# Normalisations, small scalings and sums with epsilon on VectorE as operations with two tensors

## The chip, the cores and the metric

One core of a Trainium2 chip runs the kernel. The metric is the device time of one execution in microseconds (us); less is better. The engines are TensorE (PE; its weight loads are PEld), VectorE (DVE), ScalarE (ACT), GpSimd (POOL) and SyncE (SP), which issues the DMAs. SBUF is the on-chip memory that all of them reach; PSUM holds what TensorE writes.

## The reference, cut to what matters

Two transformer blocks on x of 32 x 256 x 256 (batch, tokens, features), with a context of 77 tokens for each batch entry:

```
h1 = _ln(x, ln1_g, ln1_b)                     # 16 heads of 16, self attention
x  = _attn(h1, h1, a1_...) + x
h2 = _ln(x, ln2_g, ln2_b)                     # 16 heads, attention to the 77 context tokens
x  = _attn(h2, context, a2_...) + x
h3 = _ln(x, ln3_g, ln3_b)
a, g = split(h3 @ ff_w1 + ff_b1)
x  = a * gelu(g) @ ff_w2 + ff_b2 + x
# second block
x  = x + _mha(_layernorm(x, g1, beta1), _layernorm(context, g1, beta1), ...)   # 8 heads of 32
U  = (_layernorm(x, g2, beta2) @ W_in.T + b_in) @ Bmat
s  = silu(s @ A.T) + u_t                      # a scan over the 256 tokens
out = x + states @ Cmat + mod
```

`_ln` is (x - mean) * rsqrt(var + 1e-5) * g + b. In `_attn` the queries, keys, values and probabilities are rounded to steps of a quantiser: the probabilities are exp(...) / sum / step, rounded and held to at most 255. So the program has five layer norms over x, one over the context, and three softmaxes whose sums are inverted and scaled.

## The kernel before, in words

The 32 batch entries are taken in 16 pairs. A pair has 512 tokens, which lie as four tiles of 128 tokens (partitions) x 256 features. Each pair goes through the stages n (first norm and projections), a (self attention, second norm), x (context attention), b (third norm, feed-forward), c (fourth norm), y (second block's attention) and d (fifth norm, called `l` in the names of tiles, and the drive of the scan). The stages of different pairs overlap: in each round every engine walks through a list written out by hand (`PE_ORDER`, `ACT_ORDER`, `DVE_ORDER`, `POOL_ORDER`, lines 67 to 128), in which each step belongs to a pair at its own lead. `run` (line 371) unrolls the first and last rounds and loops over the ones between. Engines wait for one another through semaphores alone, and each engine takes its own list strictly in order. After the rounds comes the scan, one TensorE product and one ScalarE SiLU for each of 256 steps, and the final sums.

The steps that the change touches are all on VectorE:

- `normed` (L751 to 757): four instructions for each norm of a pair, one for each tile, `xn <- (xr - mean) * rstd`, 128 x 256 in f32. The tiles are `xnA` (norms a and b) and `xnB` (norms n, c and l). Mean and rstd are columns of one value per partition, given as scalars. TensorE then turns the four tiles (L1096), and GpSimd adds a bias row to `xr` in place (L486), which has to wait for the norm of that tile.
- `mean_var` (L749): `ve <- var + EPS`, 128 x 4; GpSimd raises it to -0.5 (L479).
- `a_context_mean` and `a_context_norm` (L917, L924): the same for the context, 77 partitions.
- `a_max` (L875 to 881): the maximum over a group of four heads from PSUM (L878), and then `biA <- nmA * scale`, 128 x 4, which ScalarE's exponentials (L640) take as their bias.
- `a_factor` (L883 to 888): `rcA <- 1 / smA`, then `rA <- max(rcA * inv_step, 0)`, 128 x 4, which GpSimd's scaling of the probabilities (L527, four instructions of 128 x 256 for each group) waits for.
- `x_factor` (L947 to 954): the same with 128 x 8 for the context attention (`r`), before GpSimd's L543.

GpSimd works on SBUF alone. Its large instructions are L527, L543, L551, L566, L536, L559 and L486; all of them read and write SBUF. It runs beside VectorE throughout the rounds.

Of the kernel before, what the change touches and what calls it, by code (L numbers as in the profile page):

```python
# [8 lines left out]
ALU = mybir.AluOpType  # L9
# [3 lines left out]
P = 128  # L13
B, T, D = 32, 256, 256
M = 77
PAIRS = B // 2
NT = 2 * T // P
# [6 lines left out]
EPS = 1e-5  # L24
ROUND = 1.5 * 2.0 ** 23
SHIFT = 1024.0
RING = 4
HEADS = 4
# [12 lines left out]
DQ1, DK1, DV1, DW1, DQ2, DK2, DV2, DW2 = range(8)  # L41
# [184 lines left out]
def build(nc, x, ctx, pp, wsq, w1, w2, win, bmat, cols, rows, steps, cc, aa, wprog, consts, out):  # L226
    with ExitStack() as stack:
        def sb(name, shape, dt=F32):
            return stack.enter_context(nc.sbuf_tensor(name, shape, dt))

        def done(name, per):
            return Done(stack.enter_context(nc.semaphore(name)), per)
# [18 lines left out]
        inv_step = sb("inv_step", [P, 8])  # L251
        scale12 = sb("scale12", [P, 2])
        ostep12 = sb("ostep12", [P, 2])
        round_s = sb("round_s", [P, 1])
        minus_half = sb("minus_half", [P, NT])
        ones = sb("ones", [P, 1])
        wdrive = sb("wdrive", [P, NC, S])
        bdrive = sb("bdrive", [S, 1])
# [4 lines left out]
        xr = sb("xr", [P, RING, NT, D])  # L263
# [9 lines left out]
        st_s, mv_s, ve_s, rs_s = ({ln: sb(f"{what}_{ln}", [P, NT] + shape) for ln in "nabcl"}  # L273
                                  for what, shape in (("st", [6]), ("mv", [2]), ("ve", []), ("rs", [])))
# [8 lines left out]
        nmA, biA, smA, rcA, rA = (sb(n, [P, GROUPS, HEADS]) for n in ("nmA", "biA", "smA", "rcA", "rA"))  # L283
        mx2, sm2, rc2, r2 = (sb(n, [P, CELLS, 8]) for n in ("mx2", "sm2", "rc2", "r2"))
# [13 lines left out]
        cx = sb("cx", [M, 2, D])  # L298
        cst, cmv = sb("cst", [M, 2, 6]), sb("cmv", [M, 2, 2])
        cve, crs = sb("cve", [M, 2]), sb("crs", [M, 2])  # L300
        cn = sb("cn", [M, 2, D])
# [18 lines left out]
        setup_dve, setup_pe = done("setup_dve", 0), done("setup_pe", 0)  # L320
# [6 lines left out]
        st, mv, ve, rs, xn = ({ln: done(f"{ln}_{what}", per) for ln in "nabcl"} for what, per in (  # L327
            ("stats", NT), ("mean_var", NT), ("var_eps", 1), ("rstd", 1), ("normed", NT)))
        xb = {ln: done(f"{ln}_bias_added", NT) for ln in "nabc"}
        c_st, c_mv, c_ve, c_rs, c_n = (done(n, p) for n, p in (  # L330
            ("ctx_stats", 2), ("ctx_mean_var", 2), ("ctx_var_eps", 1), ("ctx_rstd", 1), ("ctx_normed", 2)))

        a_c, a_pq = done("a_clipped", N_PROJECTIONS), done("a_quantised", N_INTS)
        a_s, a_mx, a_bi, a_e, a_rc, a_r, a_q, a_t, a_pt, a_av = (done(n, p) for n, p in (
            ("a_scores", GROUPS), ("a_max", GROUPS), ("a_bias", GROUPS), ("a_exp", HEADS * GROUPS),
            ("a_recip", GROUPS), ("a_factor", GROUPS), ("a_probs", HEADS * GROUPS), ("a_probs_turned", GROUPS),
            ("a_probs_T", GROUPS), ("a_attended", GROUPS)))
        x_s, x_mx, x_d, x_e, x_sm, x_rc, x_r, x_pm, x_pq, x_t, x_pt, x_av = (done(n, CELLS) for n in (
            "x_scores", "x_max", "x_shifted", "x_exp", "x_sum", "x_recip", "x_factor", "x_scaled", "x_probs",
            "x_probs_turned", "x_probs_T", "x_attended"))  # L340
# [6 lines left out]
        e_in, e_p, e_f, e_out = (done(n, p) for n, p in (  # L347
            ("end_x_loaded", 16), ("end_product", 2), ("end_sum", 2), ("end_stored", 16)))
        N_WEIGHT_DMAS, N_SMALL_DMAS = 8, 8
        N_MEMSETS, SETUP = 5, 19  # L350

        xv = x.rearrange("(i b) (h p) d -> i p (b h) d", b=2, p=P)
        outv = out.rearrange("(i b) (h p) d -> i p (b h) d", b=2, p=P)
# [3 lines left out]
        def settle(engine):  # L357

            engine.nop(nofuse=True)

        def known(j):

            return isinstance(j, int)
# [111 lines left out]
        def _(pool):  # L475
# [92 lines left out]
            pool.memset(vA[:], 0.0).then_inc(setup_dve.sem, 1)  # L568
            pool.memset(v2[:], 0.0).then_inc(setup_dve.sem, 1)
            pool.memset(minus_half[:], -0.5).then_inc(setup_dve.sem, 1)  # L570
            pool.memset(ones[:], 1.0).then_inc(setup_dve.sem, 1)
            pool.memset(round_s[:], ROUND).then_inc(setup_dve.sem, 1)
            pool.wait_ge(small_in.sem, 16 * N_SMALL_DMAS)
# [7 lines left out]
        def _(act):  # L581
# [70 lines left out]
            def a_context_turn_out(j, _):  # L652
                if not (known(j) and j == 0):
                    G.wait_full(act, [("a_project", 6, j - 1), ("a_project", 7, j - 1)], settle)
                act.wait_ge(*G.full("a_context_turn", 0, j))
                act.activation(cxT[:].rearrange("p c m -> p (c m)"), bankG[:, G.bank["a_context_turn", 0], 0:4 * M],
                               ACT.Identity).then_inc(G.read("a_context_turn", 0, j)[0], 1)
# [10 lines left out]
            def b_context_out(j, _):  # L668
                if not (known(j) and j == 0):
                    G.wait_full(act, [("b_key3", 0, j - 1), ("b_value3", 0, j - 1)], settle)  # L670
                act.wait_ge(*G.full("b_context", 0, j))
                for c in range(NC):
                    ins = act.activation(cnT[:, c], bankG[:, G.bank["b_context", 0], c * 2 * M:(c + 1) * 2 * M],
                                         ACT.Identity, bias=cols_s[:, BETA1 + c:BETA1 + c + 1],
                                         scale=cols_s[:, G1 + c:G1 + c + 1])
                ins.then_inc(G.read("b_context", 0, j)[0], 1)
# [60 lines left out]
        def _(dve):  # L737
# [5 lines left out]
            def mean_var(ln, j):  # L743
                dve.wait_ge(*st[ln].at(j, NT - 1))
                settle(dve)
                for t in range(NT):
                    dve.bn_aggr(mv_s[ln][:, t], st_s[ln][:, t]).then_inc(mv[ln].sem, 1)
                dve.wait_ge(*mv[ln].at(j, NT - 1))
                dve.tensor_scalar(ve_s[ln][:], mv_s[ln][:, :, 1], EPS, None, ALU.add).then_inc(ve[ln].sem, 1)  # L749

            def normed(ln, xn_s, j, h):  # L751

                if h == 0:
                    dve.wait_ge(*rs[ln].at(j))
                for t in (2 * h, 2 * h + 1):
                    dve.tensor_scalar(xn_s[:, t], xr[:, j % RING, t], mv_s[ln][:, t, 0:1], rs_s[ln][:, t:t + 1],  # L756
                                      ALU.subtract, ALU.mult).then_inc(xn[ln].sem, 1)

            def n_stats(j, h):
                if h == 0:  # L760
# [4 lines left out]
            def n_mean(j, _):  # L765
                mean_var("n", j)
# [13 lines left out]
            def a_mean(j, _):  # L780
                mean_var("a", j)
# [10 lines left out]
            def b_mean(j, _):  # L792
                mean_var("b", j)
# [81 lines left out]
            def a_max(i, g):  # L875
                half = 2 * (g % 2)
                dve.wait_ge(*a_s.at(i, g))
                dve.tensor_reduce(nmA[:, g], bankS[:, half:half + 2].rearrange("p n (h m) -> p (n h) m", h=2), AX,  # L878
                                  ALU.max, negate=True).then_inc(a_mx.sem, 1)
                dve.wait_ge(*a_mx.at(i, g))  # L880
                dve.tensor_scalar(biA[:, g], nmA[:, g], scale12[:, 0:1], None, ALU.mult).then_inc(a_bi.sem, 1)  # L881

            def a_factor(i, g):  # L883
                dve.wait_ge(*a_e.at(i, HEADS * g + HEADS - 1))
                dve.reciprocal(rcA[:, g], smA[:, g]).then_inc(a_rc.sem, 1)
                dve.wait_ge(*a_rc.at(i, g))
                dve.tensor_scalar(rA[:, g], rcA[:, g], inv_step[:, DW1:DW1 + 1], 0.0,  # L887
                                  ALU.mult, ALU.max).then_inc(a_r.sem, 1)

            def a_probs_T(i, g):  # L890
                dve.wait_ge(*a_t.at(i, g))
# [19 lines left out]
            def a_context_mean(i, _):  # L911
                dve.wait_ge(*c_st.at(i, 1))
                settle(dve)
                for b in range(2):
                    dve.bn_aggr(cmv[:, b], cst[:, b]).then_inc(c_mv.sem, 1)
                dve.wait_ge(*c_mv.at(i, 1))
                dve.tensor_scalar(cve[:], cmv[:, :, 1], EPS, None, ALU.add).then_inc(c_ve.sem, 1)  # L917

            def a_context_norm(i, _):
                dve.wait_ge(*c_rs.at(i))  # L920
                if not (known(i) and i == 0):
                    dve.wait_ge(*G.full("b_context", 0, i - 1))
                for b in range(2):
                    dve.tensor_scalar(cn[:, b], cx[:, b], cmv[:, b, 0:1], crs[:, b:b + 1],  # L924
                                      ALU.subtract, ALU.mult).then_inc(c_n.sem, 1)

            def shifted(mx, n, slot, half, shifted_done, max_done, ready, j):

# [18 lines left out]
            def x_factor(i, v):  # L947
                dve.wait_ge(*x_e.at(i, v))
                dve.tensor_reduce(sm2[:, v], p2[:, v % 3], AX, ALU.add).then_inc(x_sm.sem, 1)
                dve.wait_ge(*x_sm.at(i, v))  # L950
                dve.reciprocal(rc2[:, v], sm2[:, v]).then_inc(x_rc.sem, 1)
                dve.wait_ge(*x_rc.at(i, v))
                dve.tensor_scalar(r2[:, v], rc2[:, v], inv_step[:, DW2:DW2 + 1], 0.0,  # L953
                                  ALU.mult, ALU.max).then_inc(x_r.sem, 1)

            def x_probs_T(i, v):
                dve.wait_ge(*x_t.at(i, v))
# [510 lines left out]
```

## Time and profile before

| | before |
|---|---|
| median of 3 runs | 2571.39 us (2568.0 to 2579.33) |
| the profiled execution | 2578.2 us, span from first to last instruction 2576.4 us |
| busy share of the span | PE 89%, DVE 75%, ACT 59%, POOL 46% |
| mean granted TensorE clock | 0.936 of full speed |
| self-attention scaling on POOL, L527 | 1024 instructions, 499.2 us |
| normalisation on DVE, L756 | 320 instructions, 164.56 us busy |
| `rA` L887, `biA` L881, `r` L953 on DVE | 71.64, 65.60 and 30.84 us busy |

A busy share says how long an engine worked, not that it set the pace. The chain of work that ended last is the list of pieces, each of which started when the one before it ended; only time on it moves the end. "issue" in it is time in which an engine waited for nothing that the profile shows. An instruction on VectorE overlaps the next one at its end, so its duration is longer than the distance to the next start; the busy time of a group counts overlapped time once.

### The profile page before, as it was taken

The numbers are of one execution on the slowest core, as the hardware profiler recorded it, in microseconds if no ns is written. First come the engines' busy times: TensorE is split into PE (matmuls) and PEld (weight loads), VectorE is DVE, ScalarE is ACT, GpSimd is POOL, SyncE is SP. The second block draws the span as 40 slices with busy tenths as digits, with TensorE's granted clock in tenths as the row PEclk, the third lists the DMA queues.
The fourth block names the chain that finished last, engine by engine and source line by source line (L and its number), as shares of the span: only waits on it lengthen the run. The fifth ranks groups of instructions, "written<-read, shape, count | busy, mean of one in ns | idle before, by whom it ended". The sixth has DMA issues, their size and how long they took to land.

```text
span 2576.4 us, 48953 instructions
## 1 busy us (share of the span) xinstructions
PE 2294.0 (89%) x14939; PEld 1370.9 (53%) x14939; DVE 1937.7 (75%) x4500; ACT 1532.3 (59%) x3577; POOL 1177.4 (46%) x1833
## 2 busy tenths in 40 slices
PE   4768999999999898989898999999999989878997
PEld 3434555555555555555555555555555555544554
DVE  3696989898888888888988888888888888331012
ACT  2455576767575767667675757575757575422320
POOL 1554555546463645454555555464636464200000
PEclk9678999999999898999999999999999999987996
DMA  5000000000000000000000000000000000000034
GB/s 166 1 3 1 4 1 20 1 20 2 6 16 5 18 1 21 1 21 1 21 1 21 1 21 2 21 2 6 16 5 18 1 12 1 9 9 17 13 95 147
DMA packets 45658, 48.18 MB, mean 19 GB/s; under 512 B 5067, under 2 KB 44971, under 8 KB 45099
## 3 DMA queue, kind: packets, MB, share of 16 engines
q1 hardware_dynamic: 45355, 44.46, 5.5%
q8 instruction: 151, 2.47, 0.4%
q14 instruction: 152, 1.25, 0.2%
HBM read 27.68 MB, written 16.78 MB: 17 GB/s over the span
## 4 chain that ended last, share of the span: by engine, by line
PE 46%; DVE 25%; issue 15%; POOL 8%; ACT 4%; SPq 1%; DVEq 1%; DMA 0%; POOLq 0%; ACTq 0%
PE bankG L1277 12%; PE bankG L1074 7%; DVE nmA L878 6%; PE bankG L1087 4%; PE bankT L1402 3%; DVE xnA L756 3%; PE bankT L1163 3%; PE bankS L1418 3%; POOL pq_s L527 2%; PE bankG L1069 2%; ACT p_s L640 2%; PE bankG L1300 2%; DVE xnB L756 2%; DVE pt_s L896 2%; PE bankG L1412 2%
## 5 line engine op out<-in xcount | busy, mean ns | idle before, releaser
L527 POOL TENSOR_SCALAR pq_s<-p_s,rA 128x256 f16<-128x256 f32 x1024 | 499.2, 488 | 338.5 <-DVE rA L887 252.2
L640 ACT ACTIVATE p_s<-bankS,biA,scale 128x256 f32<-128x256 f32 x1024 | 563.9, 567 | 122.7 <-DVE biA L881 113.1
L1277 PE MATMUL bankG<-hB,w_s 128*128 128x512 f32 x1024 | 497.8, 612 | 2.3 <-DVE gates L982 0.6
L878 DVE TENSOR_REDUCE nmA<-bankS 128x4 f32<-128x1024 f32 x256 | 311.4, 1217 | 30.6 <-PE bankS L1150 29.6
L543 POOL TENSOR_TENSOR pm<-p_s,r 128x616 f32<-128x616 f32 x128 | 157.7, 1232 | 312.9 <-DVE r L953 308.6
L1277 PEld LDWEIGHTS bankG<-hB,w_s 128*128 128x128 f32 x1024 | 178.1, 191 | 165.1 <-issue 138.1
L1300 PE MATMUL bankG<-w_s,gates 128*128 128x256 f32 x1024 | 255.7, 398 | 0.8 <-DVE v L975 0.8
L1163 PE MATMUL bankT<-ident,pq_s 128*128 128x128 f16 x2048 | 176.4, 236 | 60.5 <-DVE pt_s L896 36.8
L896 DVE TENSOR_SCALAR pt_s<-bankT 128x1024 bf16<-128x1024 f16 x256 | 175.0, 684 | 67.4 <-PE bankT L1163 48.9
L1300 PEld LDWEIGHTS bankG<-w_s,gates 128*128 128x128 f32 x1024 | 192.4, 196 | 42.8 <-issue 17.9
L640 ACT ACTIVATION_READ_ACCUMULATOR p_s<-bankS,biA,scale 128x1 f32 x1024 | 212.6, 208 | 0.0
L623 ACT ACTIVATE rawA<-bankG,round_s,inv_step 128x512 f32<-128x512 f32 (+2 forms) x160 | 121.4, 759 | 148.6 <-PE bankG L1074 70.2
L1163 PEld LDWEIGHTS bankT<-ident,pq_s 128*128 128x128 f16 x2048 | 134.2, 105 | 121.8 <-POOL pq_s L527 51.2
L1074 PE MATMUL bankG<-hA,wsq_s 128*128 128x512 f32 x384 | 186.9, 625 | 2.8 <-ACT hA L585 2.8
L486 POOL TENSOR_TENSOR xr<-xr,rows_s 128x256 f32 (+1 forms) x256 | 187.1, 743 | 4.2 <-DVE xnB L756 1.9
L931 DVE TENSOR_REDUCE mx<-bankS 128x8 f32<-128x616 f32 x192 | 152.0, 791 | 35.3 <-PE bankS L1323 26.2
L1063 DVE TENSOR_TENSOR xr<-bankG,xr 128x256 f32 x64 | 25.8, 423 | 200.0 <-PE bankG L1413 195.5
L934 DVE TENSOR_TENSOR p_s<-bankS,mx 128x308 f32<-128x308 f32 x384 | 165.9, 474 | 6.6
L1087 PE MATMUL bankG<-wsq_s,oTA 128*128 128x256 f32 x512 | 157.3, 435 | 9.5 <-ACT hC L585 7.0
L566 POOL TENSOR_TENSOR p_s<-p_s,rc 128x616 f32<-128x616 f32 x64 | 80.8, 1262 | 182.8 <-DVE rc L1007 182.8
L1150 PE MATMUL bankS<-kA,qA 32*128 32x512 bf16 x512 | 100.5, 414 | 48.4 <-ACT p_s L640 28.6
L691 ACT ACTIVATE gates<-bankG,cols_s 128x512 f32<-128x512 f32 x128 | 88.0, 687 | 93.0 <-PE bankG L1277 92.1
(154 smaller groups left out, 4352.4 us busy)
## 6 DMA issues: line engine op xcount, KB each, us to landing
xr<-in_x SPq DMA_DIRECT2D x16, 512.0 KB, 3.9
out<-xr SPq DMA_DIRECT2D x16, 512.0 KB, 2.9
xr<-out SPq DMA_DIRECT2D x32, 256.0 KB, 2.7
out<-xr SPq DMA_DIRECT2D x32, 256.0 KB, 2.2
wsq_s<-in_wsq SPq DMA_DIRECT2D x4, 768.0 KB, 9.5
cx<-in_ctx SPq DMA_DIRECT2D x16, 154.0 KB
w_s<-in_w SPq DMA_DIRECT2D x1, 2048.0 KB, 13.3
w_s<-in_w SPq DMA_DIRECT2D x1, 1024.0 KB, 13.7
```

The costliest lines, as they stand in the source:

```text
L486: pool.tensor_tensor(xi, xi, rows_s[:, row], ALU.add).then_inc(xb[ln].sem, 1)
L527: pool.tensor_scalar(pq1[:, g % 2, h], p1[:, g % 3, h], rA[:, g, h:h + 1], SHIFT, ALU.mult, ALU.add).then_inc(a_q.sem, 1)
L543: pool.tensor_tensor(pm2[:], p2[:, v % 3], r2[:, v].unsqueeze(2).to_broadcast([P, 8, M]), ALU.mult).then_inc(x_pm.sem, 1)
L640: act.activation(p1[:, g % 3, h], bankS[:, 2 * (g % 2) + h // 2, h % 2 * T:(h % 2 + 1) * T], ACT.Exp, bias=biA[:, g, h:h + 1], scale=scale ...
L878: dve.tensor_reduce(nmA[:, g], bankS[:, half:half + 2].rearrange("p n (h m) -> p (n h) m", h=2), AX, ALU.max, negate=True).then_inc(a_mx.s ...
L896: dve.tensor_scalar(pt_s[:, g % 2], bankT16, -SHIFT, 255.0, ALU.add, ALU.min).then_inc(a_pt.sem, 1)
L934: ins = dve.tensor_tensor(p2[:, slot, 4 * e:4 * e + 4], banks[:, e], mx[:, n, 4 * e:4 * e + 4].unsqueeze(2).to_broadcast([P, 4, M]), ALU.s ...
L1074: mm = pe.matmul(bank[:, 0:n], wsq_s[:, w, s, c * P:(c + 1) * P], h[:, s, 0:n], start=(s == 0), stop=(s == NC - 1))
L1087: mm = pe.matmul(bankG[:, G.bank[name, t], 0:D], oT[:, s * P:(s + 1) * P], wsq_s[:, w, s, :], start=(s == 0), stop=(s == NC - 1))
L1163: mm = pe.transpose(bankT16[:, at:at + P], pq1[:, g % 2, h, s * P:(s + 1) * P], ident16[:])
L1277: mm = pe.matmul(bankG[:, G.bank[name, f]], w1_s[:, s, at:at + P], hB[:, s, :], start=(s == 0), stop=(s == NC - 1))
L1300: mm = pe.matmul(bank[:, t * D:(t + 1) * D], gates[:, f, (2 * h + t) * P:(2 * h + t + 1) * P], w2_s[:, f, :], start=(f == 0 and t == 0), s ...
```

## The change

Each of the tensor_scalar instructions above, in which one tensor in SBUF meets a constant or one value per partition, becomes an instruction with two tensors in SBUF. The column of one value per partition is read as a tensor whose elements repeat (`to_broadcast`). The normalisation keeps the mean as a scalar and takes rstd as the second tensor. EPS comes from a new tile `eps_s`, filled once by GpSimd. The max with 0 after the two scalings falls away. No instruction changes its place on any engine, and no wait is added or taken away; the line numbers behind the first added line move by 1 to 5.

```diff
+        eps_s = sb("eps_s", [P, NT])
...
+            pool.memset(eps_s[:], EPS).then_inc(setup_dve.sem, 1)
...
-                dve.tensor_scalar(ve_s[ln][:], mv_s[ln][:, :, 1], EPS, None, ALU.add).then_inc(ve[ln].sem, 1)
+                dve.tensor_tensor(ve_s[ln][:], mv_s[ln][:, :, 1], eps_s[:], ALU.add).then_inc(ve[ln].sem, 1)
...
                 for t in (2 * h, 2 * h + 1):
-                    dve.tensor_scalar(xn_s[:, t], xr[:, j % RING, t], mv_s[ln][:, t, 0:1], rs_s[ln][:, t:t + 1],
-                                      ALU.subtract, ALU.mult).then_inc(xn[ln].sem, 1)
+                    dve.scalar_tensor_tensor(out=xn_s[:, t], in0=xr[:, j % RING, t], scalar=mv_s[ln][:, t, 0:1],
+                                             in1=rs_s[ln][:, t:t + 1].to_broadcast([P, D]),
+                                             op0=ALU.subtract, op1=ALU.mult).then_inc(xn[ln].sem, 1)
...
-                dve.tensor_scalar(biA[:, g], nmA[:, g], scale12[:, 0:1], None, ALU.mult).then_inc(a_bi.sem, 1)
+                dve.tensor_tensor(biA[:, g], nmA[:, g], scale12[:, 0:1].to_broadcast([P, HEADS]),
+                                  ALU.mult).then_inc(a_bi.sem, 1)
...
-                dve.tensor_scalar(rA[:, g], rcA[:, g], inv_step[:, DW1:DW1 + 1], 0.0,
-                                  ALU.mult, ALU.max).then_inc(a_r.sem, 1)
+                dve.tensor_tensor(rA[:, g], rcA[:, g], inv_step[:, DW1:DW1 + 1].to_broadcast([P, HEADS]),
+                                  ALU.mult).then_inc(a_r.sem, 1)
```

`cve` (L917) is changed as `ve`, `cn` (L924) as the normalisation of x, and `r` (L953) as `rA`.

## Rows read from the trace of the kernel before

**Rows 1.** Busy time of each engine in seven rounds of the loop and at the end.

```profile
core 0: us, PE busy (x) PEld busy (x) DVE busy (x) ACT busy (x) POOL busy (x), PEclk, DMA share, GB/s
...
1038.80:1995.80 957.00, 881.59 (x6077) 534.97 (x6076) 834.76 (x1933) 651.34 (x1457) 514.82 (x799) 0.97 0.04 11
...
2217.00:2576.00 359.00, 312.87 (x1453) 169.73 (x1451) 68.53 (x162) 93.19 (x318) 21.23 (x25) 0.87 0.17 50
```

**Rows 2.** The chain that ended last, share of the span by engine and line (page).

```profile
PE 46%; DVE 25%; issue 15%; POOL 8%; ACT 4%; SPq 1%; DVEq 1%; DMA 0%; POOLq 0%; ACTq 0%
PE bankG L1277 12%; PE bankG L1074 7%; DVE nmA L878 6%; PE bankG L1087 4%; PE bankT L1402 3%; DVE xnA L756 3%; PE bankT L1163 3%; PE bankS L1418 3%; POOL pq_s L527 2%; PE bankG L1069 2%; ACT p_s L640 2%; PE bankG L1300 2%; DVE xnB L756 2%; DVE pt_s L896 2%; PE bankG L1412 2%
```

**Rows 3.** Pieces of that chain in self attention: start us, us, what.

```profile
1134.66 0.05 DVE biA L881
1134.71 0.11 issue
...
1135.02 0.03 DVE rA L887
```

**Rows 4.** Line L756, normalisation: duration ns min/median/max, first and last start.

```profile
L756 DVE TENSOR_SCALAR xnB<-xr,mv_n,rs_n x64: 397/407/814, 29.6 to 2011.4; 128x256 f32 x44, 128x256 f32<-128x256 f32 x20
L756 DVE TENSOR_SCALAR xnA<-xr,mv_a,rs_a x64: 400/800/1303, 114.3 to 2138.1; 128x256 f32 x44, 128x256 f32<-128x256 f32 x20
...
L756 DVE TENSOR_SCALAR xnB<-xr,mv_c,rs_c x64: 394/489/815, 330.4 to 2300.7; 128x256 f32 x44, 128x256 f32<-128x256 f32 x20
```

**Rows 5.** Timeline of DVE, second norm of one pair: start us, us, instruction.

```profile
1182.65 0.74 DVE L756 TENSOR_SCALAR xnA<-xr,mv_a,rs_a 128x256 f32 x1 [0.27 <-POOL rs_a L479]
...
1183.32 1.30 DVE L756 TENSOR_SCALAR xnA<-xr,mv_a,rs_a 128x256 f32 x1
```

**Rows 6.** Timeline of POOL at the same time.

```profile
1182.52 0.73 POOL L486 TENSOR_TENSOR xr<-xr,rows_s 128x256 f32 x1
1183.20 1.27 POOL L566 TENSOR_TENSOR p_s<-p_s,rc 128x616 f32<-128x616 f32 x1
```

**Rows 7.** Other DVE lines of 256 and 512 elements: duration ns min/median/max.

```profile
L741 DVE BATCH_NORM_STATS2 st_n<-xr x64: 401/410/429, 26.3 to 1964.2; 128x6 f32 x44, 128x6 f32<-128x256 f32 x20
...
L969 DVE TENSOR_TENSOR xr<-bankG,xr x64: 396/415/426, 157.4 to 2190.3; 128x256 f32 x44, 128x256 f32<-128x256 f32 x20
...
L982 DVE SCALAR_TENSOR_TENSOR gates<-bankG,cols_s,gates x128: 733/744/752, 221.2 to 2275.2; 128x512 f32<-128x512 f32 x128
...
L990 DVE TENSOR_TENSOR xr<-bankG,xr x32: 667/675/692, 304.4 to 2295.8; 128x512 f32 x22, 128x512 f32<-128x512 f32 x10
```

**Rows 8.** Small DVE lines: duration ns min/median/max.

```profile
L887 DVE TENSOR_SCALAR rA<-rcA,inv_step x256: 228/229/641, 55.4 to 2121.2; 128x4 f32<-128x4 f32 x128
...
L881 DVE TENSOR_SCALAR biA<-nmA,scale x256: 229/229/747, 52.5 to 2114.6; 128x4 f32<-128x4 f32 x128
...
L953 DVE TENSOR_SCALAR r<-rc,inv_step x128: 230/231/652, 133.7 to 2182.4; 128x8 f32<-128x8 f32 x128
...
L749 DVE TENSOR_SCALAR ve_a<-mv_a x16: 170/170/171, 113.0 to 2134.1; 128x4 f32<-128x4 f32 x16
...
L1029 DVE TENSOR_TENSOR ostep<-step_s x2: 159/160/160, 12.3 to 12.8; 128x1 f32<-128x1 f32 x2
```

**Rows 9.** Busy time of L756 in the span, then of L881 in 31 us.

```profile
0.00:2576.40 2576.40, 164.56 (x320) 0.94 0.06 19
...
1117.00:1148.00 31.00, 2.36 (x9) 1.00 0.11 36
```

**Rows 10.** Groups of DVE by line: count | busy us, mean ns | idle before.

```profile
L887 DVE TENSOR_SCALAR rA<-rcA,inv_step 128x4 f32<-128x4 f32 x256 | 71.6, 280 | 9.0
L881 DVE TENSOR_SCALAR biA<-nmA,scale 128x4 f32<-128x4 f32 x256 | 65.6, 256 | 9.1
```

**Rows 11.** POOL's L527: duration ns; then its busy us and mean ns.

```profile
L527 POOL TENSOR_SCALAR pq_s<-p_s,rA x1024: 478/479/646, 55.8 to 2123.3; 128x256 f16<-128x256 f32 x171
...
L527 POOL TENSOR_SCALAR pq_s<-p_s,rA 128x256 f16<-128x256 f32 x1024 | 499.2, 488 | 338.5 <-DVE rA L887 252.2 <-PE bankT L1163 7.5
```

More of the change, by code:

```diff
@@ L349, in build @@
         N_WEIGHT_DMAS, N_SMALL_DMAS = 8, 8
-        N_MEMSETS, SETUP = 5, 19
+        N_MEMSETS, SETUP = 6, 19
         xv = x.rearrange("(i b) (h p) d -> i p (b h) d", b=2, p=P)
@@ L916, in a_context_mean @@
                 dve.wait_ge(*c_mv.at(i, 1))
-                dve.tensor_scalar(cve[:], cmv[:, :, 1], EPS, None, ALU.add).then_inc(c_ve.sem, 1)
+                dve.tensor_tensor(cve[:], cmv[:, :, 1], eps_s[0:M, 0:2], ALU.add).then_inc(c_ve.sem, 1)
             def a_context_norm(i, _):
@@ L923, in a_context_norm @@
                 for b in range(2):
-                    dve.tensor_scalar(cn[:, b], cx[:, b], cmv[:, b, 0:1], crs[:, b:b + 1],
-                                      ALU.subtract, ALU.mult).then_inc(c_n.sem, 1)
+                    dve.scalar_tensor_tensor(out=cn[:, b], in0=cx[:, b], scalar=cmv[:, b, 0:1],
+                                             in1=crs[:, b:b + 1].to_broadcast([M, D]),
+                                             op0=ALU.subtract, op1=ALU.mult).then_inc(c_n.sem, 1)
             def shifted(mx, n, slot, half, shifted_done, max_done, ready, j):
@@ L952, in x_factor @@
                 dve.wait_ge(*x_rc.at(i, v))
-                dve.tensor_scalar(r2[:, v], rc2[:, v], inv_step[:, DW2:DW2 + 1], 0.0,
-                                  ALU.mult, ALU.max).then_inc(x_r.sem, 1)
+                dve.tensor_tensor(r2[:, v], rc2[:, v], inv_step[:, DW2:DW2 + 1].to_broadcast([P, 8]),
+                                  ALU.mult).then_inc(x_r.sem, 1)
             def x_probs_T(i, v):
```

## The prediction

> **What bounds the kernel now.** I read the busy time by stage first. In the seven rounds between 1038.8 and 1995.8 us TensorE is busy for 881.59 of 957.00 us and VectorE for 834.76 [rows 1]: both are near full, so shares alone don't say which sets the pace. In the last 359 us, the scan, VectorE is busy for 68.53 us [rows 1], and nothing that the change touches runs there except the last norms. So the change acts on some 2200 us. The chain of work that ended last says more: TensorE holds 46% of it and VectorE 25%, POOL 8% [rows 2]. The engines take turns in each round, and an instruction of VectorE counts only where the chain passes through it. The normalisations are conspicuous there: xnA has 3% of the span and xnB 2% [rows 2]. Of 2576.4 us that is about 126 us, and the line's busy time is 164.56 us [rows 9], so about 77% of it lies on the path. rA, biA and r have no entry in that list, whose last entries are 2%.
>
> **What a normalisation costs now.** Left alone it takes 397 to 407 ns (norm n); norm a has a median of 800 ns and a maximum of 1303, norm c 489 [rows 4]. The timeline shows why. The second instruction of a norm a starts at 1183.32 and ends at 1184.62 [rows 5], while POOL's L566 runs from 1183.20 to 1184.47 [rows 6]; the first ends at 1183.39, POOL's L486 at 1183.25. Each finishes about 0.15 us after the POOL instruction that was under way. It waits for POOL and then streams its 256 values. Instructions that read one tensor from SBUF and take about one value a cycle do not wait: bn_stats on the same xr stays within 401 to 429 ns, tensor_tensor with one input in PSUM within 396 to 426, scalar_tensor_tensor with one input in PSUM within 733 to 752 [rows 7]. What sets the waiting lines apart is that they work from SBUF alone and faster: from 256 to 512 values a tensor_tensor grows by 675 - 415 = 260 ns [rows 7], and 400 ns for 256 values with two scalars leaves room for about half of that. They draw two SBUF values in the time of one.
>
> **The wider normalisation.** Same op as L982, but with both tensors in SBUF. L982 takes 744 ns for 512 values; less 260 for half of them gives 484 ns, against about 400 now, so +84 ns where POOL is idle. Where it waits, the tail behind POOL's end grows from streaming at the double rate, about 130 ns, to 260: +130 ns, and POOL's next instruction, queued behind that, is as much later. No row shows a two-tensor instruction with both inputs in SBUF beside a busy POOL. The bounds: it waits as the present one does (rows 4 and 5), or never, like L982 and L969 (rows 7). The new instruction takes two values from SBUF in a cycle, one from each tensor; in that it is nearest to L756, and I take that it waits.
>
> The trace thus prices a wait only for single-tensor instructions. The Trainium skill (SBUF — State Buffer, Who interferes with whom) says that a VectorE instruction with two SBUF inputs, too, contends with a GpSimd instruction that reads SBUF; no run here shows it yet. By that rule the sum below stands; without it the first rival does.
>
> By the medians nearly all 64 of norm a wait, about half of norms b and c, some of l, none of n: I take 160 of 320. The mean price is (84 + 130) / 2 = 107 ns; 77% of 320 are 246 on the path: **+26 us**. If the path's share were all or only half, +34 or +17. The 32 instructions of the context norm (L924) become wider by the same 84 ns, 2.7 us in all; they stand in no entry of the chain, VectorE's work for other pairs runs around them, and I take 0; uncovered, +2.7.
>
> **The small ones.** rA, biA and r take 229 to 231 ns when undisturbed, ve_a with a constant in place of the column 170, and the two-tensor product in the setup 160 [rows 8]. So a column costs about 60 ns, and the two-tensor form saves about 64 (taking 165 for 4 values). The bounds are 0, if repeating the column costs what fetching it did, and 71 (231 - 160). Those that wait for POOL end with POOL either way; I let 20% of them save nothing. How many lie on the path: 9 of the 16 biA of a round fall between 1117 and 1148 us [rows 9], the stretch in which the chain goes through VectorE, and the pieces at 1134.66 (with 0.11 us of issue behind it) and 1135.02 show how it passes through both biA and rA [rows 3]. Half of 512, times 64 ns, times 0.8: -13 us; of the 128 r, which come where TensorE leads, a third: -2.5 us. Together **-15.5 us**; with nothing saved 0, with all of them on the path -33.
>
> **The rest.** ve and cve go from 170 to about 165 ns: 96 x 5 ns, nothing; when they wait they go on waiting, and the cover is the other norms' work. The memset is one instruction in the setup beside DMAs. POOL itself: L527 has a mean of 488 ns against 479 undisturbed, up to 646 [rows 11], so 1024 x 9 = 9 us are delays by VectorE, about 160 ns each, some 57 of them. Each grows by 130: 7.5 us, of which a third on the path, **+2.5 us**; bounds 0 and +7.5.
>
> The sum is +26 - 15.5 + 2.5 = **+13 us**. The profiled execution took 2578.2 us, 6.8 above the median of the runs; put on the median it gives 2571.4 + 13 = **2584 us**, 0.5% more. About 0.5% (12.9 us) is what a measurement of this kernel can tell from no change, so this forecast lies on that bound.
>
> **Rivals.** *Two-tensor instructions do not wait for POOL.* For it speak the flat lines of rows 7, one of them the same operation. Then every normalisation costs its undisturbed step, 484 ns less the overlap of some 80 with the next, about 400 against 164.56 / 320 = 514 ns now: 114 ns off, on 246 of them -28 us; the small ones lose their waits as well: rA has a mean of 280 ns and biA of 256 [rows 10] against 229, 256 x (51 + 27) ns = 20 us, half of it on the path, -10 on top of -15.5. Sum -54, and since other engines take the path over in part, I expect -40: 2531 us. It decides as soon as norm a, now 800 ns, comes under 500. Against it: L982 draws only one of its tensors from SBUF. The Trainium skill (Perfetto Trace Analysis, Optimizing Scalar/DVE Operations) names the two-port VectorE operation as the one that holds the port shared with GpSimd; read so, this rival holds.
>
> *POOL gets in first.* The ready times of VectorE and POOL are within a few hundredths of a microsecond of each other at many norms. If the new form asks for its data later, POOL's four L527 go ahead and each lost race costs a whole 0.48 us; with 50 of them on the path +24 more, 2608 us. For it: norm c's median shows that such races already go both ways. Against it: with one scalar fewer to fetch it should ask earlier.
>
> *The price of width stays hidden and the small savings count in full.* Then 2571 - 10 = 2561 or less; against it, a longer instruction on the path always shows. *The change does not do what it says*: the engine may serve a repeated column like a scalar. Then 2571 us.
>
> **How the numbers follow.** Forecast 0.60: the sum lies on the bound, so 0.30 slower, 0.26 same, 0.04 faster. No wait 0.27: 0.23 faster, 0.04 same. POOL first 0.07: all slower. The last two 0.06: 0.05 same, 0.01 faster. Together faster 0.28, same 0.35, slower 0.37. With every term at its end at once the forecast would reach from 2571.4 + 17 - 33 = 2555 to 2571.4 + 34 + 2.7 + 7.5 = 2616; as the ends hardly meet, its own range is 2562 to 2606. The range for 8 in 10 reaches on to the first rival's time with a little below it, and to the second's: 2528 to 2608 us.
>
> **What would show it.** Right: norm n at 480 to 490 ns throughout, norm a with a median above 850, biA and rA at about 165 with their slow ones still ending with POOL, POOL's L527 at a mean of 490 to 497 ns, its slowest near 780. Wrong: norms flat at 480 with POOL busy (first rival); small instructions still at 229 (nothing saved); POOL's idle time before L527 grown by tens of us with norms unchanged (second rival).

## The result and the profile after

The changed kernel takes 2598.84 us (median of 6 runs, 2588.93 to 2601.35) against 2572.8 us before (6 runs). The ratio is 1.0090, 95% interval 1.0073 to 1.0107: 0.9% slower, some 23 to 26 us. The forecast was +13 us, 2584 us; the time lies inside the range of 2528 to 2608 us and on the slower side, but the step is about twice the one that was forecast. The page of the profiled execution of the changed kernel, busy time and chain:

```profile
span 2595.4 us, 48937 instructions
...
PE 2284.2 (88%) x14922; PEld 1369.2 (53%) x14939; DVE 1949.0 (75%) x4500; ACT 1531.6 (59%) x3577; POOL 1193.6 (46%) x1834
...
PE 48%; DVE 25%; issue 14%; POOL 7%; ACT 3%; DMA 1%; DVEq 1%; POOLq 0%; SPq 0%; ACTq 0%
PE bankG L1282 12%; PE bankG L1079 7%; DVE nmA L881 5%; PE bankG L1092 5%; DVE xnA L758 4%; PE bankT L1407 3%; DVE xnB L758 3%; POOL pq_s L528 3%; PE bankG L1074 3%; PE bankS L1423 3%; PE bankT L1168 2%; PE bankG L1305 2%; PE bankG L1086 2%; PE bankT L1253 2%; DVE clipA L849 1%
```

The shares hardly moved. On the chain, xnA went from 3% to 4% and xnB from 2% to 3% [rows 2], rounded to whole per cents. The normalisation (now L758) in the changed kernel, duration ns min/median/max:

```profile
L758 DVE SCALAR_TENSOR_TENSOR xnB<-xr,mv_n,rs_n x64: 467/477/947, 30.1 to 2026.2; 128x256 f32<-128x256 f32 x64
L758 DVE SCALAR_TENSOR_TENSOR xnA<-xr,mv_a,rs_a x64: 472/930/1433, 110.6 to 2154.2; 128x256 f32<-128x256 f32 x64
L758 DVE SCALAR_TENSOR_TENSOR xnA<-xr,mv_b,rs_b x64: 469/696/947, 183.7 to 2215.7; 128x256 f32<-128x256 f32 x64
L758 DVE SCALAR_TENSOR_TENSOR xnB<-xr,mv_c,rs_c x64: 472/619/944, 326.6 to 2316.4; 128x256 f32<-128x256 f32 x64
L758 DVE SCALAR_TENSOR_TENSOR xnB<-xr,mv_l,rs_l x64: 472/611/878, 430.0 to 2366.0; 128x256 f32<-128x256 f32 x64
```

Norm n, beside an idle GpSimd, went from 407 to 477 ns, norm a from a median of 800 to 930, norm c from 489 to 619 [rows 4]. All are wider, and they still wait. Norms b and l of the kernel before, in the same view as [rows 4], were at 485 and 412, where the new ones are at 696 and 611:

```profile
L756 DVE TENSOR_SCALAR xnA<-xr,mv_b,rs_b x64: 395/485/936, 188.1 to 2201.0; 128x256 f32 x44, 128x256 f32<-128x256 f32 x20
...
L756 DVE TENSOR_SCALAR xnB<-xr,mv_l,rs_l x64: 394/412/742, 433.0 to 2347.6; 128x256 f32 x44, 128x256 f32<-128x256 f32 x20
```

The timeline of the same norm a in the changed kernel, VectorE and then GpSimd:

```profile
1186.16 0.88 DVE L758 SCALAR_TENSOR_TENSOR xnA<-xr,mv_a,rs_a 128x256 f32<-128x256 f32 x1 [0.26 <-POOL rs_a L480]
...
1186.96 1.43 DVE L758 SCALAR_TENSOR_TENSOR xnA<-xr,mv_a,rs_a 128x256 f32<-128x256 f32 x1
...
1188.32 0.92 DVE L758 SCALAR_TENSOR_TENSOR xnA<-xr,mv_a,rs_a 128x256 f32<-128x256 f32 x1
```

```profile
1186.03 0.72 POOL L487 TENSOR_TENSOR xr<-xr,rows_s 128x256 f32 x1
1186.71 1.40 POOL L567 TENSOR_TENSOR p_s<-p_s,rc 128x616 f32<-128x616 f32 x1
1188.07 0.88 POOL L537 TENSOR_TENSOR k<-k2i,const_s 128x308 bf16<-128x308 bf16 x1
```

GpSimd's L487 ends at 1186.75 and VectorE's first instruction at 1187.04; L567 ends at 1188.11, the second instruction at 1188.39. The tail behind GpSimd is 0.28 to 0.29 us, 0.15 before [rows 5, 6]. And L567 behind a normalisation takes 1.40 us, 1.27 before [rows 6]. The small instructions, and GpSimd's L528, in the changed kernel:

```profile
L884 DVE TENSOR_TENSOR biA<-nmA,scale x256: 161/163/478, 51.9 to 2130.3; 128x4 f32<-128x4 f32 x128
...
L891 DVE TENSOR_TENSOR rA<-rcA,inv_step x256: 161/164/624, 54.7 to 2137.0; 128x4 f32<-128x4 f32 x128
...
L528 POOL TENSOR_SCALAR pq_s<-p_s,rA x1024: 478/479/773, 55.1 to 2139.0; 128x256 f16<-128x256 f32 x171
```

Their medians dropped from 229 to 163 and 164 ns [rows 8], and some still wait for several hundred. GpSimd's slowest L528 is 773 ns instead of 646 [rows 11]. The same line among the groups of the changed kernel, busy us, mean ns and idle us before it:

```profile
L528 POOL TENSOR_SCALAR pq_s<-p_s,rA 128x256 f16<-128x256 f32 x1024 | 504.8, 493 | 337.0 <-DVE rA L891 251.1 <-PE bankT L1168 8.1
```

Its mean rose by 5 ns, and its idle time is what it was [rows 11].

### The profile page after: what moved, and what is told of

Its sections match the earlier page's. It is cut to its first block, busy times and chain, and to the rows that moved or that the text cites. A ratio compares the mean times of both kernels' runs of the same rounds, so it can differ in the third digit from the quotient of the medians.

```text
span 2595.4 us, 48937 instructions
## 1 busy us (share of the span) xinstructions
PE 2284.2 (88%) x14922; PEld 1369.2 (53%) x14939; DVE 1949.0 (75%) x4500; ACT 1531.6 (59%) x3577; POOL 1193.6 (46%) x1834
## 4 chain that ended last, share of the span: by engine, by line
PE 48%; DVE 25%; issue 14%; POOL 7%; ACT 3%; DMA 1%; DVEq 1%; POOLq 0%; SPq 0%; ACTq 0%
PE bankG L1282 12%; PE bankG L1079 7%; DVE nmA L881 5%; PE bankG L1092 5%; DVE xnA L758 4%; PE bankT L1407 3%; DVE xnB L758 3%; POOL pq_s L528 3%; PE bankG L1074 3%; PE bankS L1423 3%; PE bankT L1168 2%; PE bankG L1305 2%; PE bankG L1086 2%; PE bankT L1253 2%; DVE clipA L849 1%
## 5 line engine op out<-in xcount | busy, mean ns | idle before, releaser
L528 POOL TENSOR_SCALAR pq_s<-p_s,rA 128x256 f16<-128x256 f32 x1024 | 504.8, 493 | 337.0 <-DVE rA L891 251.1
L881 DVE TENSOR_REDUCE nmA<-bankS 128x4 f32<-128x1024 f32 x256 | 311.9, 1218 | 30.2 <-PE bankS L1155 29.5
L487 POOL TENSOR_TENSOR xr<-xr,rows_s 128x256 f32 (+1 forms) x256 | 193.1, 766 | 4.8 <-DVE xnB L758 2.1
L567 POOL TENSOR_TENSOR p_s<-p_s,rc 128x616 f32<-128x616 f32 x64 | 82.6, 1291 | 188.7 <-DVE rc L1012 188.7
```

Source lines behind the costliest of these rows:

```text
L487: pool.tensor_tensor(xi, xi, rows_s[:, row], ALU.add).then_inc(xb[ln].sem, 1)
L528: pool.tensor_scalar(pq1[:, g % 2, h], p1[:, g % 3, h], rA[:, g, h:h + 1], SHIFT, ALU.mult, ALU.add).then_inc(a_q.sem, 1)
```

## The experiments

All are built from the kernel before unless said otherwise, with four to twelve runs each. Changes in us are the ratio less 1, times 2572.

| run | edit | median us | ratio, 95% interval | change us |
|---|---|---|---|---|
| changed kernel | all | 2598.84 | 1.0090 (1.0073 to 1.0107) | +23 |
| e1_norms | normalisations alone | 2612.88 | 1.0155 (1.0141 to 1.0169) | +40 |
| e2_small | biA, rA, r alone | 2565.53 | 0.9969 (0.9956 to 0.9981) | -8 |
| e3_norms_ab | norms a, b alone | 2598.25 | 1.0094 (1.0079 to 1.0109) | +24 |
| e4_norms_cl | norms c, l alone | 2584.82 | 1.0047 (1.0033 to 1.0062) | +12 |
| e5_hold_a | GpSimd held in norm a | 2560.45 | 0.9955 (0.9937 to 0.9973) | -12 |
| e6_after_hold_a | changed kernel, same hold | 2585.13 | 1.0035 (1.0023 to 1.0047) | +9 |
| e7_small_hold_a | small ones, same hold | 2544.86 | 0.9879 (0.9863 to 0.9894) | -31 |
| e8_small_eps | small ones, sums with epsilon | 2562.69 | 0.9949 (0.9936 to 0.9961) | -13 |
| e9_dve_delay | one added reciprocal per norm | 2602.69 | 1.0119 (1.0095 to 1.0143) | +31 |
| e10_small_eps_hold_ac | as e8, GpSimd held in norms a, c | 2530.67 | 0.9843 (0.9816 to 0.9869) | -40 |
| e11_dve_delay2 | two added reciprocals per norm | 2621.53 | 1.0195 (1.0177 to 1.0212) | +50 |
| e12_after_hold_ac | changed kernel, held in a, c | 2573.34 | 1.0007 (0.9992 to 1.0022) | +2 |

**The parts of the change apart.** The forecast was a difference of a large loss and a smaller gain, so each was run by itself, and the loss again in two halves.

```diff
 e1:  normed and a_context_norm as in the changed kernel, all else as before
 e2:  biA, rA and r as in the changed kernel, all else as before
 e3:  normed: scalar_tensor_tensor if ln in 'ab', else tensor_scalar as before
 e4:  the same with 'cl'
```

> The kernel before with the normalisations alone (L756 and L924) in the two-tensor form; the small scalings and the sums with epsilon stay tensor_scalar. Theory 1 (the width and the waits were priced too low): VectorE's busy time of L756 grew by 39 us with the whole change, and nearly all of that lies on the path, so about +40 us over before, and the small ones give some 15 back in the whole change. Theory 2 (the small ones save nothing, the normalisations cost what was forecast): +26 us, as the whole change. Theory 3 (the small ones, done earlier, shift POOL so that more normalisations wait): norm b's median stays near 570 ns in place of 696, and the time is under +26 us.

> The kernel before with biA, rA and r alone in the two-tensor form; normalisations and sums with epsilon as before. Theory 1: undisturbed 163 ns in place of 229, and about -15 us. Theory 2: the same durations, but 0 us, within 5. Theory 3: 0 us or more, with norms b, c and l waiting longer than before though they are unchanged.

> The kernel before with norms a and b alone in the two-tensor form (xnA). Theory 1: their busy time grew by 8.4 and 12.9 us in the whole change, all of it on the path: +21 us. Theory 2: two fifths of +26, about +11 to +15 us. Theory 3: b's median near 570 ns, +10 us or less.

> The kernel before with norms c and l alone in the two-tensor form (most of xnB). Theory 1: busy time grew by 6.1 and 7.1 us in the whole change: +13 us. Theory 2: +8 us. Theory 3: c and l keep their medians of 489 and 412 plus 80 ns, +5 us.

Measured: +40, -8, +24 and +12 us. Theory 1 holds for the normalisations in e1, e3 and e4; theory 2 falls with e1. The normalisation in e1, busy us of L756 in the whole execution and the durations of norms b and l:

```profile
0.00:2620.00 2620.00, 199.34 (x320) 0.94 0.06 18
```

```profile
L756 DVE SCALAR_TENSOR_TENSOR xnA<-xr,mv_b,rs_b x64: 467/695/947, 185.5 to 2227.1; 128x256 f32<-128x256 f32 x64
...
L756 DVE SCALAR_TENSOR_TENSOR xnB<-xr,mv_l,rs_l x64: 472/480/877, 434.2 to 2375.1; 128x256 f32<-128x256 f32 x64
```

Busy time grew from 164.56 [rows 9] to 199.34 us, 34.8 us or 109 ns for each of the 320, and the kernel by 40. Norm b's median is 695 without the small ones, as long as with them, so theory 3 falls for b. For norm l theory 3 holds: its median is 480 in e1 and 611 in the changed kernel, where the whole line (L758) is busy for 203.69 us, 4.35 more than in e1. The two halves give 24 + 12 = 36 of the 40; norm n and the context norm are left for the rest. GpSimd lost time as well in e1: it was busy for 1201.6 us, 24 more than the 1177.4 before.

The small ones alone give half of what theory 1 expected. Unchanged norm b has become slower in e2, a median of 644 against 485 before; L756's busy time, from a second view, rose to 167.80 us:

```profile
L756 DVE TENSOR_SCALAR xnA<-xr,mv_b,rs_b x64: 394/644/820, 185.2 to 2179.0; 128x256 f32 x44, 128x256 f32<-128x256 f32 x20
...
L756 DVE TENSOR_SCALAR xnB<-xr,mv_c,rs_c x64: 394/487/816, 322.0 to 2279.6; 128x256 f32 x44, 128x256 f32<-128x256 f32 x20
```

```profile
0.00:2620.00 2620.00, 167.80 (x320) 0.95 0.06 18
```

So there theory 3 has a grain of truth, 3 us of it. VectorE's busy time as a whole fell in e2 from 1937.7 to 1910.3 us, 27 us for 8 us of the kernel's time. In company the small ones seem to be worth more: 0.9955 - 0.9879 = 20 us beside the hold below. Beside the new normalisations it is 1.0155 - 1.0090 = 17 us, by the intervals 11 to 22, with the sums with epsilon, which e1 leaves as they were.

**Is it GpSimd that the normalisations wait for?** GpSimd is made to stand still while VectorE works through norm a; nothing else changes. The edit of e5, e6 and e7 (e10 and e12 have 'ac' in place of 'a'):

```diff
                 pool.tensor_tensor(rs_s[ln][:], ve_s[ln][:], minus_half[:], ALU.pow).then_inc(rs[ln].sem, 1)
+                if ln in 'a':
+                    pool.wait_ge(*xn[ln].at(j, NT - 1))
```

> The kernel before, with GpSimd waiting, after it has given norm a its rstd, until VectorE has finished the four normalisations of norm a. If their 800 to 1300 ns are waits for GpSimd's instructions, norm a falls to 400 to 410 ns for each, some 30 us less busy time of L756, and GpSimd's next steps start some 1.4 us later in each round; the time falls by 5 to 25 us. If the long durations have another cause (the tiles of norm a, TensorE, memory), they stay, and the time rises by up to 20 us.

> The changed kernel with the same hold of GpSimd during norm a. If the two-tensor form waits for GpSimd as the old form did, norm a falls from a median of 930 to 475 ns, and the price of the change for norm a shrinks to its width, about 70 ns each. The time falls by 10 to 35 us against the changed kernel. If the two-tensor form is merely slow beside a busy GpSimd for another reason, the median stays over 600.

> The kernel before with biA, rA and r in the two-tensor form (which alone gave -8 us) and the hold of GpSimd during norm a. If the gains are separate: the sum of both, -8 us and what the hold alone gives. If the hold and the small ones compete for the same slack: the larger of the two.

Norm a in e5 (old form) and in e6 (two-tensor form):

```profile
L758 DVE TENSOR_SCALAR xnA<-xr,mv_a,rs_a x64: 404/408/416, 111.2 to 2115.5; 128x256 f32 x44, 128x256 f32<-128x256 f32 x20
```

```profile
L760 DVE SCALAR_TENSOR_TENSOR xnA<-xr,mv_a,rs_a x64: 477/480/486, 112.3 to 2141.7; 128x256 f32<-128x256 f32 x64
```

With GpSimd still, the median of 800 becomes 408 and that of 930 becomes 480, each with a spread of some 10 ns. That shows it for both forms: the excess is waiting for GpSimd, and the two-tensor form waits as the old one did. What is left between them, 72 ns, is the width. The times follow: -12 us on the kernel before and 1.0090 - 1.0035 = 14 us on the changed one. The hold and the small ones together (e7) give -31 us, more than the -20 of the two alone.

**The sums with epsilon.**

> The kernel before with the small ones and the sums with epsilon in the two-tensor form, normalisations as before. 96 instructions of 170 ns become some 5 to 10 ns shorter: less than 1 us against the small ones alone, so about -8 us against the kernel before.

The edit is that of the changed kernel for `ve` and `cve`. Measured -13 us (-16 to -10 by the interval) against -8 (-11 to -5) without it. The intervals overlap. The durations of norm c differ too, a median of 410 ns in e8 (below) and 487 in e2 (above), though neither run touches norm c:

```profile
L758 DVE TENSOR_SCALAR xnB<-xr,mv_c,rs_c x64: 394/410/816, 322.0 to 2277.5; 128x256 f32 x44, 128x256 f32<-128x256 f32 x20
```

If there is a difference, part of it may be there; it isn't settled.

**What does a microsecond of VectorE in a normalisation cost?** e1 had cost more than the busy time that it added. VectorE was therefore delayed by small reciprocals ahead of each normalisation, one in e9 and two in e11.

```diff
                 for t in (2 * h, 2 * h + 1):
+                    dve.reciprocal(idle_s[ln][:, t, 0:7], step_s[:, 0:7])
                     dve.tensor_scalar(xn_s[:, t], ...
```

> The kernel before, with one reciprocal of 7 values ahead of each of the 320 normalisations, written to a tile that nothing reads: it holds VectorE for about 110 ns, as much as the two-tensor form added to a normalisation on average (34.8 us over 320), but draws one tensor from SBUF and so doesn't hold GpSimd up. If the forecast's path share of 77% was right and the rest of the +40 us is GpSimd's delay behind the wider instructions, +25 to +28 us. If all of VectorE's added time lies on the path, +35 us. If the path share is right and GpSimd's delays don't count either, the +40 us stays unexplained and this gives +27 with GpSimd's busy time unchanged.

> As the single delay, with two reciprocals ahead of each normalisation. With one, the time that VectorE spends from the first reciprocal to the end of the normalisation, summed over all 320, rose by 25 us only (norm a spends it where it waited for GpSimd anyway) and the kernel by some 31. With two it should rise by about 25 + 30 = 55 to 60 us. If each us of VectorE's time in the normalisations costs about 1.0 to 1.3 us, the kernel takes +55 to +75 us. If the first delay used up slack that is gone once, or a step that happens once (a lower clock), +45 or less. If the path share of 77% holds, +42 to +46.

Busy time of the engines in the kernel before, in e9 and in e11:

```profile
PE 2294.0 (89%) x14939; PEld 1370.9 (53%) x14939; DVE 1937.7 (75%) x4500; ACT 1532.3 (59%) x3577; POOL 1177.4 (46%) x1833
```

```profile
PE 2291.2 (88%) x14922; PEld 1372.7 (53%) x14939; DVE 1958.8 (75%) x4820; ACT 1532.9 (59%) x3577; POOL 1173.6 (45%) x1833
```

```profile
PE 2288.1 (87%) x14922; PEld 1370.0 (52%) x14939; DVE 1976.1 (76%) x5140; ACT 1534.4 (59%) x3577; POOL 1174.1 (45%) x1833
```

The probe was weaker than meant: VectorE's busy time rose by 21.1 us from 1937.7, not by 35, since a reciprocal overlaps the instruction behind it and in norm a takes the place of the wait. The first two instructions and the last of one norm a in e9's timeline (start us, us):

```profile
1192.98 0.20 DVE L757 RECIPROCAL idle_a<-step_s 128x7 f32<-128x7 f32 x1 [0.27 <-POOL rs_a L480]
1193.10 0.62 DVE L758 TENSOR_SCALAR xnA<-xr,mv_a,rs_a 128x256 f32 x1
...
1195.69 0.70 DVE L758 TENSOR_SCALAR xnA<-xr,mv_a,rs_a 128x256 f32 x1
```

It lasts from 1192.98 to 1196.39, 3.41 us, with four reciprocals in it, as long as the norm a of [rows 5] lasted without them (its four instructions in one row stand in the last section). For the 21 us the kernel took 31 us more. The second reciprocal took VectorE to +38.4 us and the kernel to +50. So the price is 1.45 and 1.30 us for each us of VectorE, by the intervals 1.2 to 1.7 and 1.2 to 1.4, against the 0.77 of the forecast. The +50 us of e11 lies between the ranges expected, which went by 55 to 60 us of VectorE's time; as it rose by 38.4 only, the total fits none of them, and the price of 1.30 is at the upper edge of the 1.0 to 1.3 named there. Twice the dose gave more again (+19 for another 17.3), so it is no effect that happens once. GpSimd's busy time stayed at 1174, so longer instructions on GpSimd are not needed for a price above 0.77. The delays did one thing more than delay: norms b, c and l met GpSimd more often, with medians of 543 to 544 ns in e9, where the shortest are 356 to 358.

**The holds, with and without the new normalisations.**

> The kernel before with the small ones and the sums with epsilon in the two-tensor form, and GpSimd held during norms a and c. If the hold pays wherever GpSimd has no time to lose less than VectorE, a further -5 us over the hold of a alone, -36 us in all. If GpSimd, whose probabilities come right behind norm c, sets the path there, +5 to +15 us over the hold of a alone.

> The changed kernel with GpSimd held during norms a and c. If the two-tensor normalisation costs its width and waits alike wherever GpSimd runs beside it, norms a and c come to 475 to 480 ns each, and it stays slower than the kernel that has the same holds and the old normalisations by 128 x 70 ns = 9 us for a and c and some 25 us for b, l and n: +30 to +38 us over that one, so -5 to +5 us against the kernel before. If the price of the two-tensor form were in the meeting with GpSimd in norms a and c alone, it would come within 10 us of it.

e10 is the fastest kernel of the study, 2530.67 us, ratio 0.9843: it keeps the parts of the change that pay, leaves the normalisations as they were, and keeps GpSimd still during norms a and c. The two holds together give 0.9949 - 0.9843 = 27 us. That the hold on c pays by itself isn't shown: e7, with the hold on a alone and without the sums with epsilon, is 9 us slower, and the intervals overlap. Part of e10's 40 us goes with a higher TensorE clock: its runs go from 2541.17 us at a mean granted clock of 0.937 of full speed to 2519.68 at 0.957, where the kernel before had 0.930 to 0.941. At 0.937 it is still 29 us under the median of the kernel before (2570.16). In e12 the new normalisations bring it to within the noise of the kernel before. Busy time of the normalisation (L760) in e10 and in e12:

```profile
0.00:2620.00 2620.00, 128.89 (x320) 0.94 0.06 18
```

```profile
0.00:2620.00 2620.00, 160.98 (x320) 0.94 0.06 18
```

32 us more busy time make 1.0007 - 0.9843 = 42 us more time, above the 30 to 38 expected, about 1.3 for one. At nearly the same clock (e12's runs at 0.936 and 0.937, 2579.45 and 2572.54 us, and e10's at 0.937) it is 31 to 38 us, 1.0 to 1.2 for one.

## Why the prediction was right or wrong

- **Width.** Forecast +84 ns beside an idle GpSimd; norm n and held norm a measured 70 and 72. Slightly too much.
- **Waiting.** Forecast that the two-tensor form waits, with a tail 130 ns longer behind GpSimd. Measured: 0.28 to 0.29 us of tail against 0.15, and 930 against 800 for norm a. Right, and e6 shows the cause. The Trainium skill (SBUF — State Buffer, Who interferes with whom) agrees with e6: a VectorE instruction with two SBUF inputs contends with a GpSimd instruction that reads SBUF.
- **The mean price.** Forecast 107 ns for each normalisation; e1 measured 109. Right, with luck in it: the width was too large, and the waits were too few. 160 of the 320 were taken to wait; before, 169 took over 430 ns, but in e1 192 took over 510. In the whole change the price is 122 ns (203.69 - 164.56 us over 320), as norm l waits more often there.
- **The path share: the step that failed.** "77% of 320 are 246 on the path: +26 us". e1 cost +40 us for 34.8 us of busy time, a factor of 1.15 where 0.77 was used; e9, e11 and the pair e10, e12 gave 1.3 to 1.45. The share of a group on the chain of one execution says how much of its present time lies there. It was used as the price of time added to all of the group, and that was too low: +26 us forecast, +40 measured, or 28.5 against 40 with the +2.5 for GpSimd, whose delays e1 holds too. That is the miss. Added up over the whole chain, the normalisations and the added reciprocals have 122.8 us of it before, 157.1 in e1, 157.5 in e9 and 169.2 in e11: 34, 35 and 46 us more, near what the kernels took. In e3 and e4 they have only 9 and 7 us more, for 24 and 12 us of time, so the chain of one execution stays a rough guide after the change as well.
- **The small ones.** Forecast -15.5 us with 64 ns saved. Measured 66 and 65 ns, and -17 us beside the new normalisations, together with the sums with epsilon (medians: 2612.88 - 2598.84 = 14). The saving is right; the time is right within the change and half of the forecast alone (-8), so its path share of a half is not borne out by itself.
- **GpSimd.** Forecast a mean of L527 between 490 and 497 ns with the slowest near 780; measured 504.8 us over 1024, 493 ns, and 773. Its busy time grew by 16 us in all (1177.4 to 1193.6), of which the forecast had the 7.5 of L527. What its delays cost, +2.5 us in the forecast, was not measured apart.
- **ve and cve** at nothing: `ve_a` and `ve_l` take 161 to 165 ns as forecast, and those of norms n, b and c go on waiting (medians 246, 348 and 265). Whether the 5 us between e8 and e2 is theirs stays open.
- **The rivals.** *No wait for POOL* fell by its own mark, norm a under 500 ns: it is 930, and only 480 with GpSimd still. *POOL gets in first*: norms b and l did come to wait more often (medians from 485 to 696 and 412 to 611), but L528 at 337 us of idle time waits as before (338.5) [rows 11], so no tens of us were lost there. What the lost races of norms b and l cost is not measured apart: norm l's median was 480 in e1 and the kernel took +40 us all the same, but norm b's rose there as well, and in e9 the norms met GpSimd more often too. *Hidden width* fell with e1, *does nothing* with the durations.
- **The sum**: +40 for the normalisations and -8 for the small ones, each alone, give +32 us; the whole change took +23. The parts do not add up, by 9 us, and the -17 above is no check on that, since it was taken from the same two runs.

Why a us of VectorE in a normalisation costs about a us or more is not settled. A delay in one engine can make another miss its turn, and the round is a ring of four lists; that is an argument, and no run here shows where the surplus arises. The clock does not give it: e9 and e11 were granted 0.932 to 0.939 of full speed, the kernel before beside them 0.928 to 0.942. Nor is it a price for all of VectorE's time: in e2 27 us less of it gave 8.

## What to carry to other kernels

Rewriting a VectorE instruction with two tensors does not free it of a busy GpSimd when both tensors lie in SBUF; it pays for tiny tiles, where a column operand costs some 65 ns, and lost here for wide ones, where the form with two column operands was 70 ns shorter. A group's share of the chain says how much of its present time lies there, not what added time will cost, which was more than it here: test the price with a small added delay, and look at what the delay moves besides. Where the trace shows two engines in each other's way, holding the one that has time to spare can pay as much as the choice of instruction (-12 us for e5, -8 for e2), and the waits can come back elsewhere.

## What the runs showed of the hardware that was not expected

The spread of norm a is the wait for GpSimd, but for some 12 ns: with GpSimd still, it shrank from 400 to 1303 ns [rows 4] to 404 to 416. The wait is mutual: the L567 shown took 1.40 us behind a two-tensor normalisation and 1.27 behind the old one [rows 6], where the shortest of its line take 1.21. Over the line the mean rose from 1262 to 1291 ns, with the longest at 1407 in both kernels. And a wait that idles GpSimd made the kernel faster. The quad of norm a that took 3.41 us on VectorE before, and the same quad in e5, the latter with the GpSimd instruction that was held (start us, us, and in brackets the idle time):

```profile
1182.65 3.41 DVE L756 TENSOR_SCALAR xnA<-xr,mv_a,rs_a 128x256 f32 x4 [0.27 <-POOL rs_a L479]
```

```profile
1166.73 1.38 DVE L758 TENSOR_SCALAR xnA<-xr,mv_a,rs_a 128x256 f32 x4 [0.27 <-POOL rs_a L479]
...
1168.43 0.73 POOL L488 TENSOR_TENSOR xr<-xr,rows_s 128x256 f32 x1 [1.81 <-DVE xnA L758]
```

GpSimd gives up 1.81 us here and VectorE gains 2.0; before, GpSimd began its L486 at 1182.52, ahead of the norm [rows 6]. But most of it is lost again a little later, where VectorE now works beside the GpSimd instructions that were held. The same two steps of that round, before and in e5:

```profile
1187.58 0.41 DVE L846 TENSOR_SCALAR clipA<-rawA 77x512 bf16<-77x512 f32 x1
1188.03 0.36 DVE L867 TENSOR_SCALAR v<-clipA 77x256 bf16<-77x256 bf16 x2
```

```profile
1169.63 0.97 DVE L848 TENSOR_SCALAR clipA<-rawA 77x512 bf16<-77x512 f32 x1
1170.64 1.30 DVE L869 TENSOR_SCALAR v<-clipA 77x256 bf16<-77x256 bf16 x2
```

That is 1.5 of the 2.0 us. In the whole execution these two groups grew from 12.8 to 33.7 us of busy time, the normalisations fell by 30, and VectorE as a whole by 9.2 (1937.7 to 1928.5). The whole kernel gained 12 us by it.
